# A rec-sys attention kernel with its last-layer and middle-layer steps reordered on TensorE and ScalarE

## What was changed

In the last-layer steps TensorE turns the new rows right after the marks and ahead of the keys of both heads, instead of between the two heads. The residual product no longer waits for the values copy; that wait stands between it and the marks product. The waits of the output product become a function of their own, which in the first-layer steps is called before the scores instead of right before the product. On ScalarE, the copy of the residual and that of the marks are two functions; in last-layer steps the order becomes residual, fields, exponentials, marks, rows, keys of head 0. In middle-layer steps the copy of the keys of head 0 stands ahead of the exponentials.

```diff
--- before.py
+++ after.py
@@ -336,7 +336,7 @@
 
         @block.tensor
         def _(pe):
-            def out_product(i, k):
+            def out_ready(i, k):
 
                 lay, p = at(k)
                 pe.wait_ge(blocks_done[lay], count(i, k) * BLOCK_DMAS)
@@ -345,13 +345,18 @@
                 if earlier:
                     pe.wait_ge(att_done[at(earlier[1])[0]], count(*earlier))
 
-                if k % L == 1:
-                    i0, k0 = back(i, k + 2, 0)
+
+                if k % L == 1 or isinstance(i, int) and i == 0:
+                    i0, k0 = back(i, k + (2 if k % L == 1 else 1), 0)
                     if turns(i0, k0):
                         pe.wait_ge(e_copied, i0 * NSET + turns(i0, k0)[-1] + 1)
                     if there(i0, k0):
                         pe.wait_ge(marks_copied, count(i0, k0) * 2)
                 pe.sem_inc(out_free, 1)
+
+            def out_product(i, k):
+
+                lay, p = at(k)
                 for jt in range(JT):
                     if lay in HALVES:
                         for c in range(2):
@@ -389,8 +394,6 @@
                 lay, p = at(k)
                 i1, k1 = back(i - 1, k + 1, 0)
                 pe.wait_ge(att_done[LASTL - 1], count(i1, k1))
-                earlier = full_before(i, k)
-                pe.wait_ge(values_copied[at(earlier[1])[0]], count(*earlier) * 2)
                 done = full_before(*back(i, k, 2))
                 pe.wait_ge(att_done[at(done[1])[0]], count(*done))
                 by_quad = inputs[lay][:, p, :, 0:F].rearrange("p (j q) f -> p q j f", q=QB)
@@ -400,6 +403,8 @@
                             residual_ps[q * Q:(q + 1) * Q, c, :], mark_w[:, H, :],
                             by_quad[:, q, c * (JT // 2):(c + 1) * (JT // 2), :], start=True, stop=True)
                 last.then_inc(marks_done, 1)
+                earlier = full_before(i, k)
+                pe.wait_ge(values_copied[at(earlier[1])[0]], count(*earlier) * 2)
                 for h in range(H):
                     for q in range(QB):
                         last = nc.tensor.matmul(
@@ -465,12 +470,16 @@
                 i1, k1 = back(i, k, 1)
                 i3, k3 = back(i, k, L)
 
+                if k % L and there(i3, k3):
+                    out_ready(i3, k3)
                 if k % L == 1 and there(i3, k3):
                     out_product(i3, k3)
                 if there(i1, k1):
                     scores(i1, k1)
                 if lay == LASTL and there(i, k):
                     mark_products(i, k)
+                if turns(i, k):
+                    turn_rows(i, k)
                 if k == NP - 1 and there(i, k):
                     dnn_product(i)
                 if k % L == 2 and there(i3, k3):
@@ -478,9 +487,6 @@
                 if there(i, k):
                     pe.wait_ge(low_done[lay], count(i, k))
                     keys_product(i, k, 0)
-                if turns(i, k):
-                    turn_rows(i, k)
-                if there(i, k):
                     if lay != LASTL:
                         values_product(i, k, 0)
                     keys_product(i, k, 1)
@@ -629,13 +635,15 @@
                         act.wait_ge(probs_turned[at(k2)[0]], count(i2, k2))
                 nc.scalar.activation(probs[:, k % 2, 0:G, 0:F], centred[:], ACT.Exp).then_inc(exp_done[lay], 1)
 
-            def copy_marks(i, k):
+            def copy_residual(i, k):
                 i3, k3 = back(i, k, L)
                 act.wait_ge(marks_done, count(i, k) * 2 - 1)
                 if there(i3, k3):
                     act.wait_ge(marked_done, count(i3, k3))
                 nc.scalar.copy(marks[:, G:GM, :].rearrange("p (c j) f -> p c (j f)", c=2),
                                residual_ps).then_inc(marks_copied, 1)
+
+            def copy_marks(i, k):
                 act.wait_ge(marks_done, count(i, k) * 2)
                 nc.scalar.copy(marks[:, 0:G, :].rearrange("p g f -> p (g f)"), marks_ps).then_inc(marks_copied, 1)
 
@@ -648,7 +656,7 @@
                 if there(i2, k2):
                     high_part(i2, k2)
                 if lay == LASTL and there(i, k):
-                    copy_marks(i, k)
+                    copy_residual(i, k)
                 if k == NP - 1 and there(i, k):
                     act.wait_ge(dnn_done, i + 1)
                     nc.scalar.copy(h1_part[:, bass.ds(i * GS, GS)], dnn_ps).then_inc(dnn_copied, 1)
@@ -656,12 +664,17 @@
                     i0, k0 = back(i, k, 1)
                     for s in turns(i0, k0):
                         copy_fields(i0, s)
+
+                if k % L == 1 and there(i, k):
+                    copy_keys(i, k, 0)
                 if there(i1, k1):
                     exponentials(i1, k1)
-                if there(i, k):
-                    copy_keys(i, k, 0)
+                if lay == LASTL and there(i, k):
+                    copy_marks(i, k)
                 for n, s in enumerate(turns(i, k)):
                     copy_rows(i, s, n)
+                if k % L != 1 and there(i, k):
+                    copy_keys(i, k, 0)
                 if there(i, k):
                     if lay != LASTL:
                         copy_values(i, k, 0)
```

## What the kernel has to compute

```python
e = emb_table[ids]                       # (2048, 24, 128)
att = e
for l in range(3):
    Q = (att @ Wq[l]).reshape(B, F, H, dh)
    K = (att @ Wk[l]).reshape(B, F, H, dh)
    V = (att @ Wv[l]).reshape(B, F, H, dh)
    scores = jnp.einsum('bfhd,bghd->bhfg', Q, K)
    probs = jax.nn.softmax(scores, axis=-1)
    att = jnp.einsum('bhfg,bghd->bfhd', probs, V).reshape(B, F, E) + att
att_out = att.reshape(B, F * E) @ final_w
d = e.reshape(B, F * E)
h = jax.nn.relu(d @ W1 + b1)
h = jax.nn.relu(h @ W2 + b2)
return jax.nn.sigmoid(att_out + jax.nn.sigmoid(h @ W3 + b3))
```

## Baseline

| | |
|---|---|
| time, median of 3 | 1261.82 us (1259.46 to 1261.89) |
| the profiled execution's own time / span | 1258.75 / 1256.9 us |
| granted TensorE clock, mean | 0.989 |
| TensorE matmul (PE) busy | 1179.4 us, 94% |
| TensorE weight load (PEld) busy | 1063.1 us, 85% |
| VectorE (DVE) busy | 894.5 us, 71% |
| ScalarE (ACT) busy | 890.6 us, 71% |
| GpSimd (POOL) busy | 396.6 us, 32% |
| chain that ended last | PE 80%, DVE 7%, ACT 6%, issue 4%, DMA 1% |

### One profiled run, no edit

The page is one execution under the profiler, slowest core; times in us unless marked ns, Lnnn a source line. Parts: engine busy times, 40 slices in busy tenths (PEclk is TensorE's granted clock), DMA queues, the critical chain, the costliest instruction groups (busy, mean ns, idle before and its releaser), DMA issues.

```text
span 1256.9 us, 62260 instructions
## 1 busy us (share of the span) xinstructions
PE 1179.4 (94%) x26847; PEld 1063.1 (85%) x26847; DVE 894.5 (71%) x1629; ACT 890.6 (71%) x1459; POOL 396.6 (32%) x424
## 2 busy tenths in 40 slices
PE   3689999999999999999999999999999999999986
PEld 2588888888888888888888888888888888888974
DVE  2357777777777777777777777777777777777863
ACT  2467777777777777777777777777777777777753
POOL 4623323322332332333243233323323323332000
PEclk9799999999999999999999999999999999999997
DMA  2211211211121121122112112111211211221110
GB/s 65 58 43 53 60 43 49 56 46 50 50 54 42 50 56 44 51 54 52 44 50 56 41 51 56 50 47 50 54 42 50 58 44 49 54 50 46 25 28 10
DMA packets 42685, 60.64 MB, mean 48 GB/s; under 512 B 18432, under 2 KB 20120, under 8 KB 42652
## 3 DMA queue, kind: packets, MB, share of 16 engines
q1 hardware_dynamic: 30364, 34.96, 11.3%
q0 software_dynamic: 12288, 25.19, 7.5%
HBM read 26.53 MB, written 0.01 MB: 21 GB/s over the span
## 4 chain that ended last, share of the span: by engine, by line
PE 80%; DVE 7%; ACT 6%; issue 4%; DMA 1%; SPq 0%; POOL 0%; ACTq 0%; DVEq 0%; POOLq 0%
PE keys_ps L425 25%; PE values_ps L445 15%; PE scores_ps L381 15%; PE out_ps L367 8%; PE out_ps L360 6%; ACT keys L618 3%; PE out_ps L460 3%; PE values_ps L405 3%; DVE row_max L712 3%; DVE centred L717 3%; ACT values L594 2%; PE out_ps L399 2%; PE values_ps L417 2%; DMA blocks<-probsT 1%; SPq L291 0%
## 5 line engine op out<-in xcount | busy, mean ns | idle before, releaser
L322 POOL DMA_INDIRECT rows<-in_L_rec_emb_table_dram,ids_now x384 | 387.3, 1009 | 688.9 <-PE out_ps L460 589.2
L618 ACT COPY keys<-keys_ps 128x768 f32<-128x768 f32 x384 | 306.8, 799 | 146.2 <-PE keys_ps L425 137.7
L445 PE MATMUL values_ps<-wv_sb,input 128*128 128x128 f32 x2048 | 277.5, 279 | 18.5 <-ACT values L594 18.3
L445 PEld LDWEIGHTS values_ps<-wv_sb,input 128*128 128x128 f32 x2048 | 262.1, 192 | 37.4 <-ACT values L594 36.8
L712 DVE TENSOR_REDUCE row_max<-scores_ps 128x16 f32<-128x384 f32 x192 | 106.7, 556 | 206.7 <-PE scores_ps L381 206.7
L425 PE MATMUL keys_ps<-high,mT_high 128*128 128x384 f32 x768 | 235.5, 388 | 13.8 <-DVE low L742 13.8
L425 PE MATMUL keys_ps<-low,mT_high 128*128 128x384 f32 x768 | 198.1, 340 | 0.1
L425 PE MATMUL keys_ps<-high,mT_low 128*128 128x384 f32 x768 | 198.0, 339 | 0.0
L742 DVE TENSOR_TENSOR low<-input,high 128x768 fp32r<-128x768 f32 x192 | 178.5, 930 | 6.0 <-ACT high L585 6.0
L594 ACT COPY values<-values_ps 128x512 f32<-128x512 f32 x256 | 150.5, 588 | 44.9 <-PE values_ps L445 33.1
L630 ACT ACTIVATE probs<-centred 128x384 f32<-128x384 f32 x192 | 101.0, 526 | 106.4 <-DVE centred L717 102.4
(11 more groups left out here) (91 smaller groups left out, 1081.9 us busy)
## 6 DMA issues: line engine op xcount, KB each, us to landing
blocks<-probsT SPq DMA_DIRECT2D x512, 64.0 KB, 2.0
rows<-in_L_rec_emb_table_dram,ids_now POOLq DMA_INDIRECT x384, 2.5
w_sb<-in_L_rec_W_dram SPq DMA_DIRECT2D x1, 384.0 KB
x_int<-in_r_x_dram SPq DMA_DIRECT2D x1, 192.0 KB, 2.5
wq_sb<-in_L_rec_Wq_dram SPq DMA_DIRECT2D x1, 192.0 KB
wk_sb<-in_L_rec_Wk_dram SPq DMA_DIRECT2D x1, 192.0 KB
wv_sb<-in_L_rec_Wv_dram SPq DMA_DIRECT2D x1, 192.0 KB
cst<-consts_dram SPq DMA_DIRECT2D x1, 145.5 KB, 3.0
```

What stands on the lines that cost most here:

```text
L322: nc.gpsimd.indirect_dma_start(out=rows[:, s * GPS + k, :], out_offset=None, in_=emb_table, in_offset=bass.IndirectOffsetOnAxis(ap=ids_now ...
L445: last = nc.tensor.matmul(values_ps[:, (jt % TV) * E:(jt % TV + 1) * E], inputs[lay][:, p, jt * QB:(jt + 1) * QB, :].rearrange("p b f -> p ...
L618: nc.scalar.copy(keys[:, h, :, :].rearrange("p b f -> p (b f)").rearrange("p (c n) -> p c n", c=2), keys_ps[:, h, :, 0:HALF]).then_inc(key ...
```

## On the chip

The edit saved 3.5% of the run time.

The changed kernel takes 1215.82 us (median of 4 runs, 1214.83 to 1220.05) against 1260.68 us before: ratio 0.9651, 95% interval 0.9624 to 0.9678, 44 us faster. The prediction had the direction and less than half of the size: 1240 us, 21 us faster.

A forecast was written before the change was run, and what follows sets the result against it. The prediction took TensorE to bound the kernel, with a recurring idle at the second half of the values product. It summed 18.3 - 2 + 4 + 1 = 21 us, so 1240 us, range 1229 to 1252.

The forecast's parts named there:

- main term: Middle-layer step: key copy ahead of exponentials removes most of the second values product's wait, 18.3 us less perhaps 2 us.
- small terms: Output product no longer waiting for turned rows, 4 us; its earlier waits and marks apart from the residual, 1 us.
- second term: Output product after the last keys matmuls: rows turned and copied earlier; a third of 0.2 us, 62 places, 4 us.
- small third term: Output product's inputs asked for before the scores, and marks apart from the residual: 1 us more.
- way to slower: Row copies ahead of first key copy put ScalarE behind: 0.5 us in 62 places, 31 us, near 1275 us; slower 0.06.

## Looking back

### Why the prediction was right in direction and half of the size

The changed kernel runs in 1215.82 us where the kernel before takes 1260.68 us. The main cause of the gain is the move of the head 0 key copy ahead of the exponentials on ScalarE in middle-layer steps: alone it brought 26 us (1233.1 against 1260.37 us, ratio 0.9792), and taking it alone out of the changed kernel cost 27 us (1243.21 us, ratio to before 0.9862 where the whole change has 0.9651).

**The mechanism of the main term was right.** The forecast said that the second half of the values product waits for a chain of scores, centring, exponentials, key copy and values copy, while the keys had been ready for a microsecond; and that with the key copy first, the values copy would end just as TensorE comes free. In the changed kernel's trace the values copy ends at 613.84 us, and the product starts at 613.90 us, 0.37 us after the last keys matmuls began, where unhindered neighbours in the stream start 0.35 us apart.

**Its size was the step that failed first.** The forecast took the wait at the 18.3 us of idle time that the profile lists for TensorE's matmuls, less 2 us. The two experiments give 26 and 27 us, some 10 us more. That is nearly half of the 23 us by which the forecast fell short; the other 12 us are in its small terms, below. The idle column begins only where the modelled end of the previous matmul lies. A keys matmul pair is shown as 0.51 us long, yet when nothing is in the way the next work starts 0.35 us after it. A wait of TensorE therefore first uses up that overlap of 0.16 us, which the profile books as busy, and only what comes on top is booked as idle. Start to start, the wait cost 0.839 - 0.373 = 0.466 us, 25 us over the 54 places, against the 18.3 us of listed idle. (The 2 us taken off for places that still wait a little were about right: 0.373 us is 0.024 us above the unhindered distance, 1 us in all.) The busy times say the same: with the key copy moved alone, the span fell by 25.4 us, of which 18.6 us were time outside busy and 6.8 us busy time (1179.4 to 1172.6 us), for the same 26847 matmuls. In the whole change busy time fell from 1179.4 to 1157.3 us, 22 of the 44 us. The Trainium skill, in Perfetto Trace Analysis, Identifying the Most-Contended Engine, says that matmul busy time does not tell how close TensorE is to its limit, because pipelined instructions look smaller in the trace. This trace agrees that it does not tell: busy went from 94% to 95% only, while the kernel became 3.5% faster. But the keys matmuls look longer here, not smaller: each is shown 0.34 us long where one starts every 0.17 us.

**The second term, an output product that no longer waits for the turned rows, was right and taken too small.** The forecast saw 0.2 us of excess between keys and output product and granted a third, 4 us. The measured fall is 0.553 to 0.441 us, 7 us over 62 places. Beside it stands a gain that the forecast put at nothing: it said that the moved transposes only delay the first head's keys. Turned before the keys, the rows let the keys of both heads run as one stream; from the first to the second pass of the second head it is 0.347 us from start to start, where it was 0.435 us with the transposes ahead of that head. The way from the transposes to the next keys became 0.056 us longer. With the smaller changes around them that is 0.05 us a step, 3 us. Together the last-layer step gained 0.159 us from the rows alone, 10 us.

**The small third term was too small as well.** The forecast gave 1 us to both the freed residual product and the earlier waits of the output product. The residual product alone brought 6 us (1253.7 us; scores to residual 0.804 to 0.742 us, which is 4 us over 62 places, and 2 us in the middle-layer step, where it shortened the same wait as the key copy's move). The earlier waits were not run alone; the first-layer step without the dense product became 0.085 us shorter, and it kept its 6.12 us in the kernels that had only the rows ahead or only the residual freed, so about 3 us are put down to them; that is by elimination and not shown by a run of its own.

**The way to slower did not occur.** The forecast feared that row copies ahead of the first key copy would put ScalarE behind and hold up the scores. In a last-layer step of the changed kernel ScalarE begins the first key copy at 607.57 us, 0.03 us after the end of those keys matmuls (607.03 + 0.51), and is idle for 0.24 us before the second head's, which ends at 609.42 us; the scores start at 609.98 us, behind the output product.

**The sum.** 16 + 4 + 1 = 21 us was forecast. Measured were 27 us for the key copy and 17 us for all the rest together (1243.21 us with the key copy late), 44 us. The distances put the 17 us at 7 for the output product, 4 for the residual product, 3 for the keys in one stream and 3 for the first-layer steps. The parts taken alone add up to more than the whole: the rows alone brought 20 us, half of it in the very wait that the key copy's move removes, because the row maximum came earlier there. That this was the work of the gathers, which began 0.95 instead of 0.78 us after the scores, agrees with the run that moved the gathers (below), but was not separated in that kernel.

### What to carry to other kernels

Size a wait of TensorE from start to start, against the same pair of instructions where nothing holds them, not from the idle column: with 0.35 us between unhindered starts and 0.51 us shown per pair, 18 us of listed idle were 25 us from start to start and worth 26 to 27 in the runs. A copy that merely stands behind a long chain in an engine's written order, while its input has been ready for a microsecond, is worth moving when the copy behind it gates the busiest engine. And before two edits are added up, ask whether both shorten the same wait.

### What the runs showed of the hardware

Indirect gathers on GpSimd, which touch neither the scores nor the row maximum, made VectorE's row maximum start later. In the kernel before, it starts 1.43 to 1.52 us after the start of the scores in 55 of 62 middle-layer steps, and these are the 55 in which the second values product is late by more than 0.3 us; a gather begins there just ahead of it, mostly 0.77 to 0.80 us after the start of the scores. In the last four steps, which have no gathers left beside them, it is 0.95 to 0.97 us, and in two steps, with such a gather, 1.12 and 1.14 us. The remaining one is telling: with the scores at 649.62 us the row maximum starts on time, 0.95 us after them, and it is the next gather that comes late, at 651.04 us, 0.94 us after the end of the last where 0.30 us is usual. With all gathers started later, all 62 middle-layer steps stood at 0.95 to 1.03 us, and that alone removed nearly the whole wait of the kernel before: 1235.92 us, with no copy moved. With the rows turned ahead alone, a gather began 0.95 us after the scores' start and the row maximum stood at 1.29 us. Not every gather nearby does it: in nearly all first-layer steps of the kernel before one began some 1.0 us ahead of the scores and none between their start and the row maximum, which started on time, 1.05 to 1.07 us after them. Through what a gather delays that start was not separated; the late signal could be TensorE's or its receipt by VectorE.

The other direction shows too: a gather of 0.94 us took 1.29 us where it began while VectorE subtracted two SBUF operands (611.46 to 612.38 us in the kernel before). The gather's length goes by how much of the VectorE operation was left when it began: of the gathers that began while an operation with two SBUF inputs ran, those with 0.1 us of it left took 0.95 us (96 in the kernel before), with 0.3 us left 1.14 us (55 with the rows turned ahead alone), with 0.5 us left 1.30 us (58 in the kernel before) and with 0.6 us left 1.46 us (40 with the gathers later). The Trainium skill, in SBUF — State Buffer, SBUF: two separate sides, has a VectorE operation with two SBUF inputs and a GpSimd operation that reads SBUF, as the gather does for its row numbers, lock each other out of a shared port pair for the whole instruction; the longer gathers agree with it. The late row maximum has one input, in PSUM, so that rule as worded does not explain it.
